# A bound on the gathers of the adjacency's entries, and indices that point past its end

### What does this kernel compute?

```python
# adj: (1354, 1354) of 0 and 1; pairs: (10000, 2), drawn from 0 to 1499
sub, obj = rel_pair_index[:, 0], rel_pair_index[:, 1]
att = ...                                     # one score per pair and head
scores = scores.at[:, sub, obj].set(att)      # a pair that names no node sets nothing
mask = (1.0 - aggregator_matrix).astype(bool) # aggregator_matrix is adj
scores = jnp.where(mask[None], -jnp.inf, scores)
...
x = _layernorm(x + aggregator_factor @ x)     # the first layer
x = _layernorm(x + adj @ adjacent_mat((adj + adj.T) * 0.5) @ x)
```

### Which lines change?

The index of a pair is no longer held at the last entry: where either node is 1354 or more, 1354 x 1354 is added, so that the index lies past the matrix's end. Each gather has a bound, the last entry, and leaves out the indices above it without an error. `kept` is set to zero at the start, so that a place that no gather writes holds 0. The clears between the gathers stay.

```diff
@@ GpSimd
                     pool.indirect_dma_start(out=kept[:, c:c + 1], out_offset=None, in_=adj_flat,
-                                            in_offset=bass.IndirectOffsetOnAxis(ap=at_idx[:, c:c + 1], axis=0)).then_inc(landed_in, 16)
+                                            in_offset=bass.IndirectOffsetOnAxis(ap=at_idx[:, c:c + 1], axis=0),
+                                            bounds_check=N * N - 1, oob_is_err=False).then_inc(landed_in, 16)
                     pool.memset(paced[:, :], 0.0).then_inc(pool_step, 1)
@@ VectorE
+            main(dve.memset(kept[:, :], 0.0))
             dve.wait_ge(pairs_in, 32)
             main(dve.tensor_scalar(pg[:, :, :], raw[:, :, :], 0.0, float(N), ALU.is_lt, ALU.mult))
             main(dve.tensor_tensor(pf[:, :, :], raw[:, :, :], pg[:, :, :], ALU.add))
             main(dve.scalar_tensor_tensor(ok2[:, :], pf[:, :, 1], float(N), pf[:, :, 0], ALU.mult, ALU.add))
-            dve.tensor_scalar(at_idx[:, :], ok2[:, :], 0.0, float(N * N - 1), ALU.max, ALU.min).then_inc(idx_ready, 1)
+            main(dve.tensor_tensor(ok[:, :], pf[:, :, 0], pf[:, :, 1], ALU.max))
+            main(dve.tensor_scalar(ok[:, :], ok[:, :], float(N), float(N * N), ALU.is_ge, ALU.mult))
+            dve.tensor_tensor(at_idx[:, :], ok2[:, :], ok[:, :], ALU.add).then_inc(idx_ready, 1)
```

### What did one profiled run look like?

One profiled execution on the slowest core, in us unless ns is written; L12 is line 12 of the kernel. 1 busy time (PEld: TensorE's weight loads), 2 busy tenths in 40 slices (PEclk: granted clock), 3 DMA queues, 4 the chain that ended last, 5 costly groups with the idle time before them and its releaser, 6 DMA issues.

```text
span 221.6 us, 3128 instructions
## 1 busy us (share of the span) xinstructions
PE 187.5 (85%) x887; PEld 85.5 (39%) x887; DVE 138.2 (62%) x357; ACT 86.2 (39%) x133; POOL 100.3 (45%) x177
## 2 busy tenths in 40 slices
PE   0008999989999999958999989956899999999980
PEld 0003444433444444423665434422344444444430
DVE  7789765999999786628520440566754443796342
ACT  6035755589688453413311112030222221274113
POOL 5888888888888887888882170000100000000000
PEclk9999999999999999996999999988999999999998
DMA  4999999996029999970000052000159000043112
GB/s 133 386 355 370 363 276 343 395 393 155 0 51 335 407 398 282 390 216 0 0 3 0 4 177 81 3 1 0 50 157 340 5 0 3 5 183 144 47 47 75
DMA packets 17090, 36.45 MB, mean 164 GB/s; under 512 B 4066, under 2 KB 4192, under 8 KB 17074
## 3 DMA queue, kind: packets, MB, share of 16 engines
q1 hardware_dynamic: 14066, 34.55, 45.2%
q0 software_dynamic: 3008, 1.72, 3.3%
HBM read 23.84 MB, written 12.41 MB: 164 GB/s over the span
## 4 chain that ended last, share of the span: by engine, by line
PE 43%; POOL 33%; issue 10%; DVE 8%; DMA 3%; ACT 1%; DVEq 1%; SPq 0%; ACTq 0%
POOL kept L505 29%; PE ps L713 13%; PE ps L725 11%; PE ps L781 10%; POOL paced L507 4%; PE ps L846 3%; PE ps L962 2%; PE ps L798 2%; DMA kept<-in_adj_t,at_idx 2%; ACT xs L702 1%; DMA raw<-in_pairs 1%; PE ps L835 0%; PE ps L840 0%; DVEq L411 0%; DVE work L1449 0%
## 5 line engine op out<-in xcount | busy, mean ns | idle before, releaser
L505 POOL DMA_INDIRECT kept<-in_adj_t,at_idx x79 | 81.6, 1033 | 22.8 <-POOL paced L507 21.1
L749 PE MATMUL ps<-terms,at 128*128 (+1 forms) x242 | 54.9, 389 | 3.4 <-DVE terms L1066 2.4
L749 PEld LDWEIGHTS ps<-terms,at 128*128 (+1 forms) x242 | 23.8, 100 | 34.3 <-issue 2.9
L781 PE MATMUL ps<-terms,bm 128*128 128x512 f16 x132 | 32.9, 398 | 0.0
L749 PE MATMUL ps<-terms,bm 128*128 (+1 forms) x110 | 23.9, 379 | 0.0
L713 PE MATMUL ps<-stage,at 128*128 128x512 f16 x96 | 22.0, 379 | 0.0
L781 PEld LDWEIGHTS ps<-terms,bm 128*128 128x128 f16 x132 | 13.1, 104 | 16.4 <-issue 4.9
L725 PE MATMUL ps<-stage,at 128*128 128x512 f16 x80 | 18.1, 379 | 0.0
L653 ACT ACTIVATE u<-ps 128x512 f32<-128x512 f32 x10 | 5.5, 601 | 29.1 <-PE ps L781 21.6
L749 PEld LDWEIGHTS ps<-terms,bm 128*128 (+1 forms) x110 | 10.7, 98 | 13.0
L1563 DVE TENSOR_TENSOR u<-u,ps 128x512 f32<-128x512 f32 x11 | 7.5, 687 | 13.2 <-PE ps L962 13.2
(11 more groups left out here) (224 smaller groups left out, 251.6 us busy)
## 6 DMA issues: line engine op xcount, KB each, us to landing
work<-in_adj SPq DMA_DIRECT2D x6, 677.0 KB, 9.1
bm_rows<-bm SPq DMA_DIRECT2D x10, 352.0 KB
bm<-in_adj_t SPq DMA_DIRECT2D x5, 677.0 KB, 16.6
u<-in_adj_t SPq DMA_DIRECT2D x4, 677.0 KB, 10.8
stage<-in_adj SPq DMA_DIRECT2D x4, 677.0 KB, 9.1
u_rows<-u SPq DMA_DIRECT2D x10, 257.5 KB
x_rows<-xs SPq DMA_DIRECT2D x10, 256.0 KB
xs<-x_rows SPq DMA_DIRECT2D x10, 256.0 KB
```

What stands on the lines that cost most here:

```text
L505: pool.indirect_dma_start(out=kept[:, c:c + 1], out_offset=None, in_=adj_flat, in_offset=bass.IndirectOffsetOnAxis(ap=at_idx[:, c:c + 1], ...
L749: m = pe.matmul(ps[:, bank_of(i), :], matrix[:, bass.ds(k, 1), i * P:(i + 1) * P].rearrange("p o n -> p (o n)"), terms[:, s, bass.ds(k, 1) ...
L781: m = pe.matmul(ps[:, bx_bank(i), :], bm[:, k, i * P:(i + 1) * P], terms[:, s, k, :], start=(k == 0 and s == 0), stop=(k == C - 1 and s == 1))
```

### How long did it take before?

| | before |
|---|---|
| time, median of 3 (lowest to highest) | 227.04 us (226.12 to 227.36) |
| profiled execution, its own time | 223.59 us |
| its span | 221.6 us |
| granted TensorE clock, mean | 0.98 |
| TensorE (PE) busy | 187.5 us, 85% |
| VectorE (DVE) busy | 138.2 us, 62% |
| GpSimd (POOL) busy | 100.3 us, 45% |
| ScalarE (ACT) busy | 86.2 us, 39% |
| chain that ended last, by engine | PE 43%, POOL 33%, DVE 8%, DMA 3% |

### Did it help?

Run time went up by 19.4%.

The changed kernel took 266.54 us (median of 10 runs, 264.99 to 268.89), the kernel before 226.0 us beside it (10 runs, 221.67 to 227.53). The ratio is 1.1935 (95% interval 1.1853 to 1.2018): slower by about 40 us. A ratio here compares undisturbed runs alone, so it can differ from the quotient of two medians. The profiled execution has a span of 264.2 us against 221.6.

The account below looks back on a forecast made before the run. The prediction took GpSimd's row of gathers, up to TensorE's wait for the 64th, as the bound: 227.0 us + 0.5 us for later indices + 0.6 us for longer gathers gave 228.1 us, range 223.8 to 232.5 us.

Parts of the forecast that it names:

- the change adds nothing but three VectorE instructions: Ahead of the first gather: three VectorE instructions added, no gather, clear or wait removed; first gather about 0.5 us later.
- a gather costs 10 ns more in the likeliest case: In each GpSimd gather: comparing indices or loading the bound adds 10 ns, 0.6 us in all, possibly some tens of ns.
- The multiplier: At TensorE's wait for the 64th gather: 64 gathers count in full, so every 10 ns per gather is 0.64 us.
- the later indices cost 0.5 us: On VectorE ahead of the first gather: two chained instructions start it, and everything behind it, about 0.5 us later.
- the clear of `kept` would fit into the wait for the pairs: On VectorE at the start: the memset of kept fits into the 0.26 us wait for the pairs.
- leaving entries out might shorten a gather: In the gathers: leaving out about a fifth of the pairs may shorten each; 60 ns or more would bring at least 3.8 us.
- The faster end of the range: At TensorE's wait: gathers 60 ns or more shorter use up its idle 3.33 us, ending at about 223.9 us.
- The sign: Whole kernel: slower by over 0.5% given 0.43, within 0.5% 0.30, faster by over 0.5% 0.27.

### Why was the prediction wrong?

The main cause: the bound puts a register write in front of each gather, so that the write stands between the gather and its wait for the clear (the small tile that GpSimd clears behind each gather). The write starts 0.02 us behind the clear and takes 0.03 us, and the gather starts only 0.73 us behind the write: 0.79 us behind the clear instead of 0.27. TensorE waits for the 64th gather, and over the 63 steps from the first to it the later starts make 33.2 us of the 42.6 us between the two profiled spans. The number that shows it: with the bound written into a register once, ahead of all gathers, the kernel took 227.35 us instead of 266.54.

- **That the change adds nothing but three VectorE instructions** failed. In this kernel a gather with a constant bound is two instructions, and the diff does not show the first. The trace does: 79 MOVEs of 29 ns on GpSimd's sequencer. The kernel's wait for the clear stands ahead of both: the MOVE starts 0.02 us behind the clear, and the gather 0.73 us behind the MOVE.
- **That a gather costs 10 ns more in the likeliest case, perhaps some tens of ns for the comparison or the loading of the bound,** is the step that decided the miss. Measured from the first to the 64th it is 576 ns for each step: on average 527 ns for the later start and 47 ns for the longer gather (53 ns at the median). Even the 0.02 us and the 29 ns of the MOVE itself fit "some tens of ns"; what was missing is the half microsecond by which a gather starts later (0.79 us behind the clear, not 0.27) when another instruction stands between the wait and it.
- **The multiplier was right.** The forecast counted each added time 64 times, up to TensorE's wait for the 64th gather; the row of gathers up to it grew by 36.28 us, of 42.6 us in all.
- **That the later indices cost 0.5 us** was about right for VectorE, 0.63 us. The first gather also paid the later start behind its wait (0.97 us behind the indices instead of 0.29), so it came 1.31 us later. That the clear of `kept` would fit into the wait for the pairs held: VectorE's first work on the pairs began at 3.17 us instead of 3.08, but in two kernels without that clear, the one with the bound alone and the one with an increment, it began at 3.12 and 3.17.
- **That leaving entries out might shorten a gather** failed: 1002 ns with entries left out and 1002 ns with the bound alone and none left out.
- **The faster end of the range,** 223.9 us, was added up a little wrong: 227.0 us less TensorE's idle 3.33 us is 223.7. Nothing hangs on it.
- **Three terms were not foreseen.** The data of the 64th gather came sooner, with 3.13 us from its start to TensorE's sums instead of 5.63, at a time when the other loads were over. Against that, the later batches, which had been ready in time, were now waited for (2.30 and 2.68 us), and TensorE's matmuls took 2.58 us more, 1.69 us of it at a lower granted clock behind the first of these waits.

What makes the write dear was tested by itself. An increment of a semaphore in the same place, in the kernel before and with no bound at all, gave 263.66 us and a gather 0.76 us behind the increment. Two register writes for each gather, placed ahead of the wait, gave 227.91 us and the stretch of 0.27 us. So it is not the register that a gather reads, nor the number of writes: a write and an increment alike delay the gather when they stand between the wait and it.

The traces show the times alone: 0.26 us of "issue" from the clear to a gather with nothing between the wait and it, 0.73 to 0.76 us from the MOVE or the increment to a gather behind one. What GpSimd does in that time is in no row here.

The sign could have been read in the trace of the kernel before, at its other gathers, where a wait and an increment stand ahead; the trace has that increment, of 17 ns, at 125.9 us. The timeline there:

```profile
125.70 0.16 DVE L1242 CAST first_i<-ps 128x2 int32<-128x2 f32 x1 [0.96 <-PE ps L798]
126.67 0.95 POOL L519 DMA_INDIRECT xs<-in_x,first_i  x1 [8.41 <-DVE first_i L1242]
```

From the index's last write to the gather it is 0.81 us, while the first gather of the matrix's entries, with nothing between the wait and it, started 0.29 us behind its indices.

What remains of the bound without that cost is small: 0.65% (interval 0.18 to 1.12) with the writes ahead of the wait, 1.9% (0.5 to 3.3) with one write for all. In the profile with the writes ahead of the wait TensorE's sums come 2.81 us later than before: 0.72 us for the first gather and 4.58 us over the 63 steps to the 64th, less 2.49 us for its sooner landing. The 227.91 us of that run lie close to the 228.1 us that were forecast, but that is luck: a step cost 73 ns and not 10, and the landing gave much of it back.

### What carries over to other kernels?

An option that takes a number, such as a bound, can put an instruction of its own between a wait and the instruction that it is given to, as the 79 MOVEs here show. On a row of dependent gathers, let nothing stand between the wait and the gather: set such registers once ahead of the row (227.35 us here) or ahead of the wait (227.91 us), and put no increment there (263.66 us). In a trace, a repeated stretch called "issue", in which an engine waits for nothing that the profile shows, behind a MOVE or a semaphore instruction of a queue is the sign to look for; here it was 0.73 to 0.76 us. The cost counts where such a row ends in a wait of the engine that sets the pace, as TensorE's wait for the 64th gather did here.

### What did the runs show of the hardware?

- A gather of 128 single floats without a bound took 949 ns at the median, with a bound 1002 ns, and left-out entries made no difference to it. In the kernel before, 54 of the 79 took 0.95 us and the longest 1.87 us.
- With a sequencer instruction of 17 to 29 ns between the wait and a gather, the gather started 0.79 us (a register write of 29 ns) or 0.81 us (a semaphore increment of 17 ns) behind the clear instead of 0.27 us, about 0.5 us later.
- On VectorE the work behind a sequencer instruction started far sooner. In the kernel before, one of 0.02 us started 0.03 us behind the landing of the fourth batch, at 99.78 us, and VectorE's work started 0.04 us behind it, against the 0.73 to 0.76 us of the gathers. The half microsecond is shown for gathers on GpSimd only.
- The median time from a gather's issue to its landing fell from 5.5 us before to 2.5 us after, but in these two runs this goes with the other traffic and not with the bound or the spacing of the gathers. From 4 to 50 us, with 361 GB/s moved before and 370 after, it was 5.8 us at a gather every 1.36 us and 5.7 us at one every 1.93 us. From 100 to 120 us, with 1 GB/s or less, it was 2.5 and 2.4 us. The slower row reaches further into the quiet stretch: 32 of its 79 gathers start behind 100 us, against 12.
